# Last two batches of a low-rank expert stage: own banks, x product ahead of the gates, gates on VectorE, six unread products

### What is the reference?

```python
# x: (16, 128, 256), one batch b = 128 tokens; E = 6, R = 16, TOP_K = 2
h = layernorm(x)
logits = h @ W_router + b_router                 # 6 per token
gates = softmax(logits), kept for the TOP_K largest, 0 elsewhere
y = h @ W_base + b_base + (h @ A_s) @ B_s
for e in range(E):
    y = y + gates[:, e:e+1] * ((h @ A_r[e]) @ B_r[e])
out = x + y
```

### What does the change do?

For batches 14 (`LATE`) and 15 (`LAST`) only:

- batch 15 uses bank 1 in place of bank 7, and `xT` has two buffers; both batches transpose the low-rank columns into bank 2;
- the product of x with the base weights is issued in the piece LORA, after the copy of DOWN and before the transpose of the low-rank columns, into columns 0 to 255 of the batch's bank;
- the router bias is added on VectorE straight from the bank (new piece SUM), ahead of ScalarE's copy, and the comparisons, gates and the scaling of the low-rank columns go to VectorE (new pieces ABOVE, EQUAL, ADD, LORA). GpSimd keeps the copy of the 16 ungated columns;
- in batch 15, three products of the ones matrix into bank 3, which nothing reads, stand before the transposes (TR), and three more between the product of x and the transpose of the low-rank columns.

```diff
-    b_m = net.banks[7]
+    LATE, LAST = NB - 2, NB - 1
+    b_ms, b_turn = [net.banks[1] if b == LAST else net.banks[7] for b in range(NB)], net.banks[2]
...
-    xt = sb("xT", [P, 2, P])
+    xt = sb("xT", [P, 2, 2, P])
...
+            elif piece == "LORA" and b >= LATE:                     # GpSimd
+                pool.wait_ge(s_cp, 2 * b + 2)
+                wait(pool, s_ht, b)
+                pool.tensor_copy(hw[:, 0:RANK], low[:, 0:RANK]).then_inc(s_hw, 1)
...
+            elif piece == "SUM":                                    # VectorE
+                if b >= LATE:
+                    dve.wait_ge(s_d, b + 1)
+                    dve.wait_ge(s_eg, b)
+                    dve.tensor_tensor(lg_last[:], b_ms[b][:, C + NL:C + NL + NE], net.router_b[:], ALU.add).then_inc(s_g2, 1)
...
+            elif piece == "ABOVE":
+                if b >= LATE:
...
+                    dve.tensor_tensor(above[:], other, own, ALU.subtract).then_inc(s_g2, 1)
+            elif piece == "EQUAL":
+                if b >= LATE:
...
+                    dve.scalar_tensor_tensor(out=equal[:], in0=above[:], scalar=0.0, in1=net.tri6[:], op0=ALU.is_equal,
+                                             op1=ALU.mult).then_inc(s_g2, 1)
+            elif piece == "ADD":
+                if b >= LATE:
...
+                    dve.scalar_tensor_tensor(out=above[:], in0=above[:], scalar=0.0, in1=equal[:], op0=ALU.is_gt,
+                                             op1=ALU.add).then_inc(s_g2, 1)
...
+            elif piece == "GATEb" and b >= LATE:
+                dve.wait_ge(s_g2, gated(b) + 6)
+                dve.scalar_tensor_tensor(out=gate[:], in0=rank[:], scalar=1.5, in1=eg[:], op0=ALU.is_lt,
+                                         op1=ALU.mult).then_inc(s_g2, 1)
+            elif piece == "LORA":
+                if b >= LATE:
...
+                    dve.scalar_tensor_tensor(out=hw[:, RANK:NL].rearrange("p (e r) -> p e r", r=RANK),
+                                             in0=low[:, RANK:NL].rearrange("p (e r) -> p e r", r=RANK), scalar=rs[:],
+                                             in1=gate[:].unsqueeze(2).to_broadcast([P, NE, RANK]), op0=ALU.mult,
+                                             op1=ALU.mult).then_inc(s_hw, 1)
...
             elif piece == "DOWN":                                   # ScalarE
                 act.wait_ge(s_d, b + 1)
-                wait(act, s_hw, b)
-                act.copy(low[:], b_m[:, C:C + NL + NE]).then_inc(s_cp, 1)
+                wait(act, s_hw, low_ranks(b))
+                if b >= LATE:
+                    act.wait_ge(s_g2, gated(b) + 1)
+                act.copy(low[:], b_ms[b][:, C:C + NL + NE]).then_inc(s_cp, 1)
...
             if piece == "TR":                                       # TensorE
+                if b == LAST:
+                    take(pe, prev.left, 3)
+                    net.spin(pe, 3, 3)
                 pe.wait_ge(s_xn, b + 1)
-                wait(pe, s_o, b)
...
+                elif b == LAST:
+                    take(pe, prev.left, 1)
+                    pe.wait_ge(s_o, b - 1)
+                else:
+                    pe.wait_ge(s_o, b)
...
             elif piece == "LORA":
-                pe.wait_ge(s_hw, b + 1)
-                pe.transpose(b_m[:, 0:P], hw[:], net.ident[:]).then_inc(s_ht, 1)
+                if b >= LATE:
+                    pe.wait_ge(s_cp, 2 * b + 2)
+                    for a in range(2):
+                        pe.matmul(b_ms[b][:, 0:C], xt[:, bp, a, :], net.w_moe[:, a, NL + NE:NL + NE + C], start=a == 0, stop=False)
+                    take(pe, prev.left, 2)
+                    pe.wait_ge(s_hwt, b)
+                    if b == LAST:
+                        net.spin(pe, 3, 3)
+                pe.wait_ge(s_hw, low_ranks(b + 1))
+                pe.transpose((b_turn if b >= LATE else b_ms[b])[:, 0:P], hw[:], net.ident[:]).then_inc(s_ht, 1)
             elif piece == "UP":
                 pe.wait_ge(s_hwt, b + 1)
...
-                pe.matmul(b_m[:, C:2 * C], hwt[:], net.b_moe[:], start=False, stop=True).then_inc(s_up, 1)
+                out = b_ms[b][:, 0:C] if b >= LATE else b_ms[b][:, C:2 * C]
+                if b < LATE:
+                    for a in range(2):
+                        pe.matmul(out, xt[:, bp, a, :], net.w_moe[:, a, NL + NE:NL + NE + C], start=a == 0, stop=False)
+                pe.matmul(out, hwt[:], net.b_moe[:], start=False, stop=True).then_inc(s_up, 1)
...
-        def spin(pe, count):
+        def spin(pe, count, bank=7):
 
             for _ in range(count):
-                pe.matmul(net.banks[7][:, 0:P], net.ones[:], net.ones[:], start=True, stop=True)
+                pe.matmul(net.banks[bank][:, 0:P], net.ones[:], net.ones[:], start=True, stop=True)
```

More of the change, by code:

```diff
@@ L156 @@
     ("moe", "dve"): phases("""
-        LN@4.755 LNb@4.889 LNc@4.896 XN@4.919 LOGIT@5.262 RANK@5.272 GATE@5.299 GATEb@5.337 UP@5.939"""),
+        LN@4.755 LNb@4.889 LNc@4.896 XN@4.919 SUM@5.252 LOGIT@5.262 ABOVE@5.265 EQUAL@5.266
+        ADD@5.267 RANK@5.272 GATE@5.299 GATEb@5.337 LORA@5.347 UP@5.939"""),
     ("moe", "act"): phases("""
@@ L1712, in moe_stage, with gated, low_ranks @@
     X = net.X
-    b_m = net.banks[7]
+    LATE, LAST = NB - 2, NB - 1
+    b_ms, b_turn = [net.banks[1] if b == LAST else net.banks[7] for b in range(NB)], net.banks[2]
+    def gated(b):
+        return 9 * min(b, LATE) + 7 * max(b - LATE, 0)
+    def low_ranks(b):
+        return min(b, LATE) + 2 * max(b - LATE, 0)
     stats, mv, ve, rstd = sb("stats", [P, 6]), sb("mean_var", [P, 2, 2]), sb("var_eps", [P, 2, 1]), sb("rstd", [P, 2, 1])
     xn = sb("xn", [P, C])
-    xt = sb("xT", [P, 2, P])
+    xt = sb("xT", [P, 2, 2, P])
     low = sb("low_rank_logits", [P, NL + NE])
     lg, nmx, eg, sm, rs = sb("logits", [P, NE]), sb("neg_max", [P, 1]), sb("exps", [P, NE]), sb("sum", [P, 1]), sb("inv_sum", [P, 1])
-    gate = sb("gates", [P, NE])
+    gate, lg_last = sb("gates", [P, NE]), sb("logits_last", [P, NE])
     above, equal, rank, sel = sb("above", [P, NE, NE]), sb("equal", [P, NE, NE]), sb("rank", [P, NE]), sb("selected", [P, NE])
@@ L1753, in pool_program @@
                 pool.tensor_tensor(rstd[:, bp, :], ve[:, bp, :], net.mhalf[:], ALU.pow).then_inc(s_rstd, 1)
+            elif piece == "LORA" and b >= LATE:
+                pool.wait_ge(s_cp, 2 * b + 2)
+                wait(pool, s_ht, b)
+                pool.tensor_copy(hw[:, 0:RANK], low[:, 0:RANK]).then_inc(s_hw, 1)
+            elif b >= LATE:
+                pass
             elif piece == "LOGIT":
@@ L1805, in dve_program @@
                 dve.tensor_scalar(xn[:], xb, mv[:, bp, 0:1], rstd[:, bp, :], ALU.subtract, ALU.mult).then_inc(s_xn, 1)
-            elif piece == "LOGIT":
-                dve.wait_ge(s_g2, 9 * b + 1)
-                dve.tensor_reduce(nmx[:], lg[:], AX.X, ALU.max, negate=True).then_inc(s_lg, 1)
+            elif piece == "SUM":
[3 more added lines that the diff above has]
+                    dve.tensor_tensor(lg_last[:], b_ms[b][:, C + NL:C + NL + NE], net.router_b[:], ALU.add).then_inc(s_g2, 1)
+            elif piece == "LOGIT":
+                dve.wait_ge(s_g2, gated(b) + 1)
+                if b >= LATE:
+                    dve.wait_ge(s_eg, b)
+                dve.tensor_reduce(nmx[:], (lg_last if b >= LATE else lg)[:], AX.X, ALU.max, negate=True).then_inc(s_lg, 1)
+            elif piece == "ABOVE":
+                if b >= LATE:
+                    other = lg_last[:].unsqueeze(1).to_broadcast([P, NE, NE])
+                    own = lg_last[:].unsqueeze(2).to_broadcast([P, NE, NE])
+                    dve.wait_ge(s_hw, low_ranks(b))
+                    dve.wait_ge(s_g2, gated(b) + 1)
+                    dve.tensor_tensor(above[:], other, own, ALU.subtract).then_inc(s_g2, 1)
+            elif piece == "EQUAL":
+                if b >= LATE:
+                    dve.wait_ge(s_g2, gated(b) + 2)
+                    dve.scalar_tensor_tensor(out=equal[:], in0=above[:], scalar=0.0, in1=net.tri6[:], op0=ALU.is_equal,
+                                             op1=ALU.mult).then_inc(s_g2, 1)
+            elif piece == "ADD":
+                if b >= LATE:
+                    dve.wait_ge(s_g2, gated(b) + 3)
+                    dve.scalar_tensor_tensor(out=above[:], in0=above[:], scalar=0.0, in1=equal[:], op0=ALU.is_gt,
+                                             op1=ALU.add).then_inc(s_g2, 1)
             elif piece == "RANK":
-                dve.wait_ge(s_g2, 9 * b + 5)
+                dve.wait_ge(s_g2, gated(b) + 4 + (b < LATE))
                 dve.tensor_reduce(rank[:], above[:], AX.X, ALU.add).then_inc(s_g2, 1)
@@ L1814, in dve_program @@
                 dve.reciprocal(rs[:], sm[:]).then_inc(s_g2, 1)
+            elif piece == "GATEb" and b >= LATE:
[4 more added lines that the diff above has]
+                if b >= LATE:
+                    dve.wait_ge(s_g2, gated(b) + 7)
+                    dve.wait_ge(s_cp, 2 * b + 2)
```

(41 more changed lines are left out.)

### What does the profiler show before the change?

One profiled execution on the slowest core, in us unless ns is written; L12 is line 12 of the kernel. 1 busy time (PEld: TensorE's weight loads), 2 busy tenths in 40 slices (PEclk: granted clock), 3 DMA queues, 4 the chain that ended last, 5 costly groups with the idle time before them and its releaser, 6 DMA issues.

```text
span 675.5 us, 20670 instructions
## 1 busy us (share of the span) xinstructions
PE 615.7 (91%) x7592; PEld 389.5 (58%) x7592; DVE 515.5 (76%) x1325; ACT 469.0 (69%) x1153; POOL 420.1 (62%) x762
## 2 busy tenths in 40 slices
PE   7698898897999999999999887899999999999983
PEld 7566665576788887644444433455555555555542
DVE  4888988899988985788887858577887777777521
ACT  3598888987888755588888772666666666666650
POOL 6655886988999999977776313234455444545322
PEclk9999999999999999999999999899999999999997
DMA  8899735312110105365554534443434353453100
GB/s 289 188 215 225 88 68 111 74 47 66 41 40 32 37 7 74 52 102 87 80 80 90 80 64 71 81 82 65 77 69 69 75 95 76 77 77 61 28 9 16
DMA packets 163605, 55.15 MB, mean 82 GB/s; under 512 B 148976, under 2 KB 161456, under 8 KB 163376
## 3 DMA queue, kind: packets, MB, share of 16 engines
q1 hardware_dynamic: 161456, 53.68, 40.8%
q0 software_dynamic: 2048, 0.14, 0.2%
HBM read 16.82 MB, written 5.24 MB: 33 GB/s over the span
## 4 chain that ended last, share of the span: by engine, by line
PE 49%; POOL 24%; DVE 8%; issue 8%; DMA 6%; ACT 3%; SPq 1%; POOLq 0%; ACTq 0%; DVEq 0%
PE bank L1335 4%; POOL mix_hidden_parts L1494 4%; PE bank L1002 4%; PE bank L1282 3%; PE bank L1268 3%; DMA l1x_qT<-l1x_neg_maxT 3%; PE bank L1307 2%; PE bank L1289 2%; DVE l_neg_max L575 2%; PE bank L990 2%; PE bank L1867 2%; PE bank L976 2%; DMA l_kT<-l_k_stack 2%; PE bank L1022 2%; PE bank L1311 2%
## 5 line engine op out<-in xcount | busy, mean ns | idle before, releaser
L1237 ACT ACTIVATE l1x_probs<-bank 128x512 f32<-128x512 f32 x192 | 106.0, 596 | 67.1 <-PE bank L1311 42.2
L1183 DVE TENSOR_REDUCE l1x_neg_max<-bank 128x2 f16<-128x448 f32 (+1 forms) x192 | 116.0, 641 | 30.1 <-PE bank L1289 29.1
L889 DVE TENSOR_REDUCE l1a_neg_max<-bank 128x4 f16<-128x512 f32 x128 | 81.5, 679 | 6.4 <-PE bank L976 6.0
L936 ACT ACTIVATE l1a_probs<-bank 128x512 f32<-128x512 f32 x128 | 69.7, 594 | 23.9 <-PE bank L990 21.5
L1138 POOL DMA_DIRECT2D l1x_qT<-l1x_neg_maxT x64 | 37.7, 601 | 49.3 <-ACT l1x_neg_maxT L1233 49.2
L1757 POOL TENSOR_TENSOR moe_logits<-moe_low_rank_logits,router_bias 128x6 f32<-128x6 f32 x16 | 3.3, 207 | 79.1 <-ACT moe_low_rank_logits L1835 79.1
L1680 PE MATMUL bank<-mix_xT_parts,w_ternary 128*128 128x256 f16 x384 | 47.4, 273 | 0.8 <-DVE mix_hidden L1558 0.8
L575 DVE TENSOR_REDUCE l_neg_max<-bank 128x4 f16<-128x512 f32 x64 | 42.2, 670 | 5.5 <-PE bank L695 5.4
L1680 PEld LDWEIGHTS bank<-mix_xT_parts,w_ternary 128*128 128x128 f16 x384 | 37.1, 98 | 10.2 <-issue 3.1
L639 ACT ACTIVATE l_probs<-bank 128x512 f32<-128x512 f32 x64 | 34.8, 595 | 4.0 <-PE bank L718 1.9
L1289 PE MATMUL bank<-l1x_kT,l1x_qT 64*64 64x224 f16 (+1 forms) x1024 | 36.2, 238 | 0.0
(11 more groups left out here) (271 smaller groups left out, 1844.8 us busy)
## 6 DMA issues: line engine op xcount, KB each, us to landing
ctx_projected<-mix_ctx_projected SPq DMA_DIRECT2D x16, 192.0 KB, 1.9
l1x_ctx_projected<-ctx_projected SPq DMA_DIRECT2D x16, 160.0 KB, 2.6
mix_ctx_in<-ctx_in SPq DMA_DIRECT2D x16, 128.0 KB, 2.2
out_dram<-moe_out SPq DMA_DIRECT2D x16, 128.0 KB, 2.1
x_residual<-x_in SPq DMA_DIRECT2D x1, 1536.0 KB, 9.8
w_f<-w_in SPq DMA_DIRECT2D x2, 704.0 KB, 10.3
w_attn_f<-w_l_in SPq DMA_DIRECT2D x4, 256.0 KB, 3.5
q_stack<-q_begin_in SPq DMA_DIRECT2D x1, 1024.0 KB, 5.4
```

The lines of the kernel that those rows point to most:

```text
L889: dve.tensor_reduce(mm[:, 16 * j + 4 * s:16 * j + 4 * s + 4], b_s[c % 3][:].rearrange("p (r k) -> p r k", k=P), AX.X, ALU.max, negate=True ...
L936: act.activation(prob[:, c, :], b_st[c % 2][:], ACT.Exp).then_inc(s_exp, 1)
L1183: dve.tensor_reduce(mm[:, first:first + count], scores, AX.X, ALU.max, negate=True).then_inc(s_max, 1)
L1237: act.activation(prob[:, c, :], b_st[c % 2][:], ACT.Exp).then_inc(s_exp, 1)
```

### How fast was the old version?

| What | Value |
|---|---|
| Time, median of 3 runs | 678.85 us (677.14 to 679.56) |
| The profiled execution's own time | 677.69 us |
| Its span | 675.5 us |
| Mean granted clock of TensorE, share of full speed | 0.985 |
| TensorE busy | 91% of the span |
| VectorE / ScalarE / GpSimd busy | 76% / 69% / 62% |
| Last four 16.9 us slices, TensorE busy tenths | 9 9 8 3 |
| Last four slices, granted clock in tenths | 9 9 9 7 |

### Did it help?

The edit saved 0.94% of the run time.

The changed kernel takes 673.01 us (median of 6 runs, 670.18 to 674.13), the kernel before 679.2 us (median of 6, 675.41 to 683.33). The ratio is 0.9906 with a 95% interval of 0.9876 to 0.9935, so the change gains 0.65% to 1.24%, about 4.4 to 8.4 us of 679.2. The profiled execution took 672.55 us, its span is 670.4 us: 5.1 us less than the 675.5 us before.

The account below looks back on a forecast made before the run. From about 662 us the last batch was taken as one chain of dependent pieces with nothing left to overlap. Gains 0.7 + 1.6 + 1.9 + 0.2 = 4.4 us, 678.85 - 4.4 = 674.45; predicted 674.4 us, range 672.8 to 676.4.

Parts of the forecast that it names:

- the products: Last batch's x product and low-rank product: 1.9 us from the x product no longer holding the other back, 0.2 us from clock.
- the gates: Batch 15, low-rank copy to end of scaling: 3.63 us becomes 2.0 us as nine dependent VectorE operations, gaining 1.6 us.
- the handover: Batch 14 to 15: own bank lets transposes start before batch 14's sum; at most 1.37 us free, 0.7 us counted.
- three links: Last batch's dependent chain: transposes' start, gate operations, and the x product holding back the low-rank product; cuts shorten the kernel directly.
- their order: Batch 15: x product runs while VectorE works on the gates, no longer delaying the low-rank product; 1.9 us gained.
- the clock: TensorE in the last batch: its clock falls less because the engine is less idle; 0.2 us gained.
- just about fit: Batch 15: x product plus three unread products should just about fit into the time VectorE works on the gates.
- The rival: Last batch: TensorE at half clock, VectorE's pieces delay the last attention residual some 0.8 us; about 679.6 us; slower 0.03.

### Why was the prediction right, and where its terms were off?

The main cause: behind the last residual of the attention stage the kernel is one chain of dependent work, and the change shortens it from 12.94 to 7.75 us by moving work and waits out of it. 2.43 us of the 5.19 come from the products (from the transpose of the low-rank columns to the end of the last sum), 1.46 us from the gates (from the first read of the router's logits to that transpose), 1.33 us from the handover (from the end of the last residual to the transposes of batch 15). The measured times fell from 679.2 to 673.01 us, ratio 0.9906 (0.9876 to 0.9935).

- Forecast: 674.4 us, a gain of 4.4. The time is 673.01 us, 6.2 below 679.2; the traces show 5.19 us gained in the chain, and the rest lies within the scatter of whole times. The sum held because the chain and its three links were rightly named. The sizes of the terms were less right, and in two of the links errors cancel: that much is luck.
- The gates, 1.6 us forecast, were worth 1.46. Nine operations on VectorE were estimated at 2.0 us in all; from the first read of the logits to the scaled columns they took 664.70 - 662.91 = 1.79 us, against 3.63 us before. (The forecast calls all nine dependent; the row maximum and the reciprocal stand beside the chain, and seven depend on each other.) That would be 1.84 us; 0.38 of it was lost again, as the transpose then waited for TensorE. With the gates back on GpSimd the link took 3.67 us, and the whole chain grew by 1.86 us, since batch 14's last product, and the unread products behind it, then hold up the transposes of batch 15 as well. A 36-element piece starts 0.23 us after the one it depends on when VectorE does it, 0.33 to 0.41 us when GpSimd does, and VectorE needs three of them where GpSimd needs five. The Trainium skill, "GPSIMD Engine Reference", section 3.1, names two software dispatch hops on GpSimd against one on VectorE among the terms that make an elementwise operation dearer there. The trace agrees in direction; it does not show the hops.
- The handover, 0.7 us forecast, was worth 1.33, nearly all of the 1.37 us that the forecast called the most it could be. The step that failed was to charge the unread products, batch 14's early x product and VectorE's new pieces against it, and to give batch 14 no gain of its own. The first three unread products ran in the wait for the normalised x, which came at 661.21 us with the transposes at 661.27, and without the six products the handover was no shorter (2.14 us against 2.10). VectorE's new pieces did not delay the last residual: VectorE stood idle for 0.52 us ahead of it, waiting for TensorE. And batch 14's sum ended 2.38 us after that residual instead of 3.28, as its gates and its x product are out of the way. Either alone is enough: 2.47 us with the gates back on GpSimd, 2.37 us with the x product behind the transpose and no unread products, and in all three VectorE turns to the sum right behind the normalised x. With the transposes made to wait for that sum again, the handover lost only 0.43 us; the other 0.90 us do not need a bank of their own.
- The products, forecast as 1.9 us for their order and 0.2 us for the clock, were worth 2.43. The 1.87 us by which the x product held the last product back were read as the work itself, but before the change it ran at half clock (granted clock 0.50, 1.2 GHz), after 3.72 us without work for TensorE. With the x product put back behind the transpose the link cost only 2.70 - 1.79 = 0.91 us more at full clock; at half clock, with the same order and without the unread products, it took 4.04 us. So of the 2.43 us about 0.9 are the order and about 1.5 the clock (4.22 - 2.70). The term for the order was 1.0 us too large and that for the clock 1.3 us too small; that they came out near the measured sum is luck.
- The unread products were said to just about fit behind the x product. They did not quite: the scaled columns waited 0.43 us for their transpose, and without the six products the gates were 0.29 us shorter at the same full clock.
- The rival, that TensorE stays at half clock through the whole last batch and all is lost (about 679.6 us), did not come: from the transposes of batch 15 to its last product TensorE's clock was full.
- What kept the clock full: either the early x product or the unread products was enough in these traces. With neither, the clock fell to half and the products took 4.04 us; with the early x product alone they took 1.81 us, with the unread products alone 2.70 us, both at full clock. The six products alone, added to the kernel before, gained 0.54 us of the products' 2.43, so they are not the cause of the gain.

What stays open: links and clock were read from one trace of each kernel. How often the kernel before ends at full clock, and the changed one at half, was not tried.

### What carries over to other kernels?

At the end of a kernel, where nothing is left to overlap, read the chain link by link from the last piece that all depends on: there a microsecond taken out is a microsecond gained, whatever the busy shares say. Before a matmul's duration is booked as work, see at which clock it ran: if it follows idle time, work that can be moved into that idle time gains twice, by its own length and by the clock of what comes behind it. Unread products that hold the clock are a second choice to real work in the same gap: here they cost 0.29 us once the x product stood there, and with them in place the early x product was worth 0.47 us in the last batch instead of 2.23.

### What did the runs show of the hardware that was not expected?

- The clock came down at different places for the same list of work. The product that precedes the last residual took 1.13 us in the changed kernel and 2.02 us with batch 14's and 15's x product put back behind the transpose, though TensorE's instructions in the microseconds ahead of it are the same and the idle time right before it was 0.55 us in both; with the six products added to the kernel before, batch 14's x product took 2.08 us instead of 1.13. The Trainium skill, "TensorE: Matmul & The Clock Gate", part 1, says that the window of the activity monitor is free-running and does not reset when a kernel starts, so that the same kernel runs more or fewer of its first matmuls at the low clock from run to run. These traces agree with the variation; they do not show the monitor.
- The clock can fall after the idle time is over. With the six products added to the kernel before, the transpose after 3.03 us of idle time took 0.33 us, as at full clock, and the granted clock then fell, to 0.57 on average from 668 to 670 us, while TensorE was busy throughout. With the x product late and no unread products the transpose after 1.97 us of idle time took 0.30 us, and the x product behind it 2.08 us.
- After 1.56 us of idle time (gates on GpSimd, with the six products) the clock stayed full, after 1.97 us (late x product, without them) it fell. The length of the gap right before is no guide in these traces: after 3.03 us the clock had not yet fallen when work began again, and in the product of 2.02 us above it fell after 0.55 us.
